# Nine of thirteen steps of a key sort moved behind the main sort, and their store behind two loads

**Profiler page.** How to read it: one execution, slowest core, us unless ns; L and a number is a source line. 1 busy time by engine, 2 the same in 40 slices (tenths; PEclk the granted TensorE clock), 3 DMA queues, 4 the chain that set the end, 5 groups by cost and what they waited for, 6 DMA issues and landing times.

```text
span 1429.5 us, 36646 instructions
## 1 busy us (share of the span) xinstructions
PE 825.3 (58%) x13365; PEld 644.3 (45%) x13365; DVE 1062.8 (74%) x2708; ACT 468.7 (33%) x836; POOL 877.9 (61%) x893
## 2 busy tenths in 40 slices
PE   0333334249999926656999736666566565645431
PEld 0323333237787726552434325655556554534431
DVE  6999888878877847978666465666666666787887
ACT  0243343325555528852333302212112121312111
POOL 0055766547777740017777777777777777777750
PEclk9999555559979958967999955555555555555555
DMA  7200000122222240111111101111111111111110
GB/s 164 38 23 23 31 29 30 34 56 64 60 62 60 66 170 2 40 28 13 10 10 10 10 9 12 12 12 12 12 15 12 12 12 12 12 25 12 25 24 15
DMA packets 82175, 45.72 MB, mean 32 GB/s; under 512 B 59831, under 2 KB 75999, under 8 KB 81762
## 3 DMA queue, kind: packets, MB, share of 16 engines
q0 software_dynamic: 27632, 19.12, 8.4%
q1 hardware_dynamic: 52322, 22.36, 7.1%
q10 hardware_dynamic: 2064, 2.10, 0.7%
HBM read 28.10 MB, written 15.93 MB: 31 GB/s over the span
## 4 chain that ended last, share of the span: by engine, by line
DVE 27%; PE 22%; issue 4%; ACT 1%; DVEq 0%; DMA 0%; SPq 0%; ACTq 0%
PE edges_acc L2465 4%; PE edges_acc L2590 4%; PE edges_acc L2598 3%; PE edges_acc L2609 3%; PE edges_h L2485 3%; PE edges_feats L2498 2%; DVE graph_left L1987 1%; DVE all_stack L2346 1%; DVE graph_left L1985 1%; DVE edges_left L1985 1%; DVE edges_left L1987 1%; ACT edges_work L2627 1%; PE edges_back L2473 1%; DVE graph_left L2427 1%; DVE edges_high L2395 1%
## 5 line engine op out<-in xcount | busy, mean ns | idle before, releaser
L338 POOL DMA_INDIRECT edges_rows<-table,all_starts_src x576 | 565.2, 981 | 177.5 <-issue 175.2
L194 DVE TENSOR_TENSOR sorting_keys<-sorting_keys 128x512 f32<-128x512 f32 (+2 forms) x370 | 210.4, 609 | 6.0 <-ACT sorting_keys L319 1.8
L750 POOL DMA_INDIRECT x_rows<-mixture_sent,mixture_slot x128 | 145.1, 1133 | 93.7 <-DVE mixture_slot L810 55.2
L755 POOL DMA_INDIRECT y_rows<-mixture_yt,mixture_xin x144 | 154.5, 1073 | 59.5 <-issue 37.3
L2661 ACT ACTIVATE edges_hotT<-edges_h 128x1024 bf16<-128x1024 bf16 x72 | 69.8, 1021 | 312.5 <-PE edges_h L2552 312.5
L1103 PE MATMUL mixture_bank<-mixture_xT,sorting_w_part 128*128 128x128 bf16 x864 | 108.8, 231 | 9.1 <-issue 3.8
L1103 PEld LDWEIGHTS mixture_bank<-mixture_xT,sorting_w_part 128*128 x864 | 82.6, 102 | 33.4 <-issue 17.0
L2609 PE MATMUL edges_acc<-edges_term_parts,edges_work 128*128 128x20 bf16 x1728 | 52.0, 179 | 69.2 <-DVE edges_term_parts L1988 69.1
L2609 PEld LDWEIGHTS edges_acc<-edges_term_parts,edges_work 128*128 128x128 bf16 x1728 | 49.3, 104 | 76.8 <-issue 76.6
L2590 PE MATMUL edges_acc<-edges_end_parts,edges_work 128*128 128x4 bf16 x1728 | 51.1, 166 | 51.1 <-DVE edges_end_parts L1988 51.1
L2634 ACT ACTIVATE edges_work<-edges_h,edges_ub 128x512 f32<-128x512 f32 x64 | 44.0, 687 | 98.2 <-PE edges_h L2485 98.2
(11 more groups left out here) (482 smaller groups left out, 2036.3 us busy)
## 6 DMA issues: line engine op xcount, KB each, us to landing
edges_rows<-table,all_starts_src POOLq DMA_INDIRECT x576, 2.4
mixture_xin<-x_rows SPq DMA_DIRECT2D x144, 49.0 KB, 1.8
all_eo<-y_rows SPq DMA_DIRECT2D x6, 512.0 KB, 6.9
y_rows<-mixture_yt,mixture_xin POOLq DMA_INDIRECT x144, 2.7
sorting_w<-in_L_ffn_w_dram SPq DMA_DIRECT2D x4, 512.0 KB, 8.4
x_rows<-mixture_sent,mixture_slot POOLq DMA_INDIRECT x128, 2.4
out_dram<-all_x_sb SPq DMA_DIRECT2D x8, 256.0 KB, 2.6
constants_src_i<-in_L_ffn_edge_index_dram SPq DMA_DIRECT2D x1, 1024.0 KB, 5.0
```

The costliest lines, as they stand in the source:

```text
L194: self.st.mark(dve.tensor_tensor(target[half], source[0], source[1], (ALU.min, ALU.max)[half]))
L338: pool.indirect_dma_start(to, None, rows, where).then_inc(done, 16)
L750: pool.indirect_dma_start(x_rows, bass.IndirectOffsetOnAxis(ap=slot[g % 2][:, c, t:t + 1], axis=0), now[c][:, t, :], None).then_inc(scatte ...
L755: pool.indirect_dma_start(y_rows, bass.IndirectOffsetOnAxis(ap=xin[j % XB][:, ROWX - 2:ROWX - 1].bitcast(U32), axis=0), yt[j % YB][:, :], ...
```

**Timings so far.**

| | us |
|---|---|
| median of three runs | 1435.48 |
| the profiled execution, its own time | 1431.27 |
| span of the profile | 1429.5 |
| VectorE busy | 1062.8 (74%) |
| GpSimd busy | 877.9 (61%) |
| TensorE matmul busy | 825.3 (58%) |
| ScalarE busy | 468.7 (33%) |
| mean granted clock of TensorE | 0.69 |

**Task.**

```python
x = x + _L0_conv_ref(_ln_c(x), L0_conv_gamma)            # channel attention per image
t = _to_tokens(x)
t = t + _L0_ffn_ref(_ln_t(t), ...)                       # 16 experts, each token in its best 2
x = _from_tokens(t, x)
x = x + _L1_conv_ref(_ln_c(x), L1_conv_kernel)           # 3x3 convolution with binary weights
t = _to_tokens(x)
t = t + _L1_ffn_ref(_ln_t(t), ...)                       # graph attention, then 4 experts
```

```python
src = jnp.concatenate([edge_index[0], loops])            # 262144 edges and a loop at each token
dst = jnp.concatenate([edge_index[1], loops])
e = jax.nn.leaky_relu(a_src[src] + a_dst[dst], negative_slope=0.2)
e_max = jax.ops.segment_max(e, dst, num_segments=M)
ee = jnp.exp(e - e_max[dst])
denom = jax.ops.segment_sum(ee, dst, num_segments=M)
alpha = ee / (denom[dst] + 1e-16)
msg = h[src] * alpha[:, :, None]
agg = jax.ops.segment_sum(msg, dst, num_segments=M)
```

**Modification.** Of the 13 steps of `sort_rest`, only those of the first two stages of the main sort (two each, four in all) stay in the loop. The other nine are issued behind the main sort's last exchange and behind `take_tops`, one after another, and then `rest_sorted` is signalled. In SyncE's queue the store of the far half, and the wait for all three stores of keys, move from ahead of the wait for the scatters to behind the two loads of expert outputs. Since the store is written into the program ahead of the code that issues the last steps, its buffer is now named by number; 13 steps end in the same buffer.

```diff
 TB = T // B
+REST_STAGES = 2
+REST_END = 1
 EARLY_TILES = 20
@@ SyncE's queue in mixture
-            sp.wait_ge(sort.rest_sorted, 1)
-            sp.dma_start(rest.rearrange("(p c) -> p c", p=P), sort.rest()).then_inc(keys_stored, 16)
             sp.wait_ge(sort.wanted, sort.WANTS + 1)
             sp.dma_start(keys[0:ES].rearrange("(p c) -> p c", p=P), sort.keys[0][:, 0:SC]).then_inc(keys_stored, 16)
-            sp.wait_ge(keys_stored, 48)
             for n in range(XB):
                 sp.wait_ge(y_sent[n], 16 * len(range(n, NTILES, XB)))
             ahead.load_outs(sp, y_rows, 0)
             ahead.load_outs(sp, y_rows, 1)
+            sp.wait_ge(sort.rest_sorted, 1)
+            sp.dma_start(rest.rearrange("(p c) -> p c", p=P), sort.keys[REST_END][:, SC:EC]).then_inc(keys_stored, 16)
+            sp.wait_ge(keys_stored, 48)
@@ VectorE's queue in mixture
                     want_turn(s, 2 + n)
-                    sort.sort_rest(dve)
+                    if s < REST_STAGES:
+                        sort.sort_rest(dve)
                 if s == STAGES - 1:
-                    sort.wait_written(dve)
-                    dve.sem_inc(sort.rest_sorted, 1)
                     ahead.take_signs(dve, ident)
@@
             dve.sem_inc(sort.wanted, 1)
             ahead.take_tops(dve, sort.keys[0])
+            while sort.far_steps <= 2 * sort.RUN:
+                sort.sort_rest(dve)
+            sort.wait_written(dve)
+            dve.sem_inc(sort.rest_sorted, 1)
```

**Estimate beforehand.** GpSimd's scatter chain was taken to bound the stage; the late store, landing at 525 to 526.5 us, plus 2.1 us would start the next stage 4.7 to 6.2 us later, unhidden: 1440.8 us, range 1437 to 1445.

**Outcome.** The edit hardly moved the run time (+0.24%).

The kernel with the change takes 1437.69 us, the median of 20 runs; the kernel before took 1434.55 us in its 20 runs over the same sittings (three of them had given the 1435.48 us above). The ratio is 1.0024, with a 95% interval of 1.0017 to 1.0031: 2.4 to 4.4 us slower. Two of the runs told of further down, one of the kernel before (1596.38 us) and one of the change (1473.34 us), were in a slow state; they are in the medians, and the ratios leave them out.

The account below looks back on a forecast made before the run.

Parts of the forecast that it names:

- GpSimd's chain of 144 scatters sets the end of the stage, not the sort.: End of the stage: the scatters run back to back until 518.3 us, so an earlier end of the sort gains nothing.
- The 141 waits: Waits ahead of GpSimd's scatters, taken as the whole stage: none was longer than 0.3 us.
- The nine steps, put behind the sort, fit into VectorE's idle time and end between 515 and 521 us.: Behind the main sort: about 13 us of sort steps fill VectorE's 15.37 us of idle time.
- The loads' bytes move until 523.6 us, the store lands behind them at 525 to 526.5: SyncE's queue: 1 MB of loads, then the 0.5 MB store at some 390 GB/s, 1.4 us plus up to 1 us.
- the same 2.1 us later: Stage border: the gap from SyncE's last issue to the next stage, carried over, giving 527 to 528.6 instead of 522.4 us.
- The store's bytes wait behind the loads' bytes.: SyncE's queue: the far half's 0.5 MB moves only after the loads' 1 MB, which ends about 523.6 us.
- Moving the steps gives and costs nearly nothing.: Main sort's loop: taking out nine steps, about 13 us, leaves the whole time nearly unchanged.
- The strongest way to no loss: GpSimd's scatters, less slowed by sort steps in the loop, end 6 us sooner, for 1435 us; no separate chance given.

**Why the prediction was right in its course and where its size was off.**

The kernel became slower, as forecast, by 3.1 us (2.4 to 4.4) where 5.3 was forecast (1440.8 us, range 1437 to 1445). At 1437.69 us it lies near the low end of that range, and its 0.24% just beyond the 0.2% up to which the prediction would have called it no change. The main cause is the store of the far half of the keys, put behind the two loads of expert outputs together with the wait for it: from the loads' issue to the start of the next stage (the border) it took 7.60 us where it had taken 2.87, and with this store moved alone, all sort steps left in place, the kernel was 6.2 us slower (ratio 1.0043, 1.0030 to 1.0057).

- *GpSimd's chain of 144 scatters sets the end of the stage, not the sort.* Right. The last scatter started at 517.14 us, before at 517.33, although the main sort ended 1.1 us sooner; each scatter but the first waited 0.3 to 0.4 us, in both kernels. The 141 waits that the prediction counted as the whole stage are those from 325 us on; the first scatter, at 320.10 us, had waited 15.8 us for its data.
- *The nine steps, put behind the sort, fit into VectorE's idle time and end between 515 and 521 us.* Right: they ended at 517.92 us, 2.3 us before SyncE came to wait for them.
- *The loads' bytes move until 523.6 us, the store lands behind them at 525 to 526.5, and the same 2.1 us later, at 527 to 528.6, the next stage starts.* The start came out at the early edge, 526.99 us, and the border cost 4.7 us. But two terms were wrong and balanced, and that is luck. The store came at the late edge: the 1.5 MB moved at 297 GB/s on the mean (eight slices of 0.8 us that sum to 1.57 MB, nearly all of it in the 5.3 us from 520.3 us on), not at 390 for the store's part, so the bytes ended near 525.6 us and SyncE's wait for the store at 526.6. (The prediction's own terms, 523.6 and 1.4 and 1, sum to 526.0 and not to 526.5.) The next stage then followed by 0.4 us and not by 2.1. The 2.1 us between SyncE's last issue and the next stage in the kernel before were no cost of passing on from SyncE: it spent 1.8 us of them waiting for other engines, of which GpSimd alone had worked beyond 510 us, and in all four traces without a late store GpSimd starts the next stage 4.08 us behind the end of its last scatter. With the late store SyncE came last, and those 2.1 us were already over.
- *The store's bytes wait behind the loads' bytes.* Right, and shown by exchanging the two: with the store issued ahead of the loads, still after the scatters, the border grew by 0.7 us instead of 4.7, and the whole took what it did before (1433.61 against 1433.23 us, ratio 1.0000, 0.9991 to 1.0009). The Trainium skill, "DMA: Bandwidth & Descriptors", section "Queues, rings and completion order", states that the DMAs issued from SyncE go to one ring on each of the 16 DMA engines, and that each engine takes a ring's descriptors in order; by that rule the store's descriptors stand behind the loads', and the exchange agrees.
- *Moving the steps gives and costs nearly nothing.* This is the step that was mis-sized. With the nine steps moved alone, and the store kept out of the loads' way, the kernel was faster by 1.7 us (ratio 0.9988, 0.9979 to 0.9997), and in a second sitting by 1.9 us (0.9988, 0.9978 to 0.9998), 2.0 us less than the same kernel with the steps in the loop. The parts add up within their intervals: 1.0043 times 0.9988 is 1.0031, and the change measured 1.0024 and, in a later sitting, 1.0030. With this term at its size the border's 4.7 us less 1.7 to 2 would have given about 3 us.
- *The strongest way to no loss, scatters less slowed by the sort and 6 us sooner at their end.* It did not come: the chain of scatters was 0.7 us shorter on the mean of eight traces (197.3 against 198.0 us) within a spread of 3 us. Where the 1.7 us arise is open; about 0.5 us of them may lie in the last stage, where the three traces with all steps in the loop take 855.6 to 855.9 us and the five with nine steps moved 855.0 to 855.5, for no reason that the traces show. What the nine steps did in the loop is plain, though: they filled waits. Without them VectorE waits 9.3 us for ScalarE's copies of turned keys, before 1.3 us, and 3.0 us more ahead of the expert products, so 12.1 us of work moved out of the loop ended it 1.1 us sooner.

The spans of the first two traces, 1429.5 us before and 1436.2 us after and so 6.7 us apart, would have misled: 4.6 us of it is the border, 2.9 us came in the next stage with a granted clock of 0.82 instead of 0.94 from 540 to 600 us, and a second trace of the same changed kernel had 0.91 there, no such loss, and a span of 1432.5 us. Whether a later border makes the low clock more frequent is open, and so is why two of the kernels with a late store are slower in the medians than their borders show: with the store moved alone it is 6.2 us where the border has 4.65 (which its interval of 4.3 to 8.2 us allows), and with the store ahead of the loads 2.0 us more than with the steps moved alone, where the borders differ by 0.7.

**What to carry to other kernels.**

A store that the end of a stage waits for belongs ahead of large loads that nobody waits for yet: behind them in the same queue it pays for their bytes. A gap between one engine's last instruction and the next stage is a cost of that engine only if it comes last; ask which engine the others wait for before adding the gap to a new path. Before moving a transfer to the end of a queue, read from the timeline what the engine does after its last issue, and what the next stage starts on. Work that fills another engine's latency inside a loop shortens the loop little when taken out; look for the wait that takes its place, and take as its yield what that leaves.

**What the runs showed of the hardware.**

An indirect DMA on GpSimd can take longer while VectorE runs two-input f32 operations on SBUF. In the kernel before, the last scatters, with VectorE idle, took 0.98 us each. In the kernel after, with the nine steps under way, they took 1.02 to 1.09 us at the same place, as these two lines of its timeline show:

```profile
510.43 1.09 POOL L757 DMA_INDIRECT y_rows<-mixture_yt,mixture_xin  x1 [0.30 <-issue]
511.83 1.02 POOL L757 DMA_INDIRECT y_rows<-mixture_yt,mixture_xin  x1 [0.30 <-issue]
```

It isn't so for every scatter. These two lines are of the kernel before, inside the loop, where a scatter under a running exchange of keys took 0.98 us too:

```profile
504.25 0.98 POOL L755 DMA_INDIRECT y_rows<-mixture_yt,mixture_xin  x1 [0.30 <-issue]
504.31 1.55 DVE L194 TENSOR_TENSOR sorting_keys<-sorting_keys 128x256 f32<-128x256 f32 x4
```

The Trainium skill, "GPSIMD Engine Reference", section "Specifications", states that GpSimd's SBUF interfaces are shared with VectorE and contend with its instructions that have two SBUF inputs; the scatters under the moved steps agree, with 0.04 to 0.11 us on 0.98.

The next stage starts when the last engine has come to the end of the block. Where that was GpSimd, its first instruction there came 4.08 us behind the end of its last indirect DMA, in four traces of three kernels (518.31 to 522.39 us in the kernel before). Where it was SyncE, standing at a wait for a store, the next stage came 0.4 us behind the end of that wait (526.57 to 526.99 us in the kernel after). Transfers that no queue waits for do not hold it up: in the kernel before, the loads' bytes were still moving until about 523.6 us.
